# First query/key/value projections directly behind the bound, and a new order of the opening of a transformer layer on one core

## The chip, the core and the metric

One core of a Trainium2 chip runs the whole program. The metric is the device time in microseconds (us) from start to end of one execution. Five engines work side by side, each on its own list of instructions, and they meet only at semaphores: TensorE (PE in the rows, with its weight loads as PEld), VectorE (DVE), ScalarE (ACT), GpSimd (POOL), and SyncE (SP), which issues most transfers.

## The reference

The layer takes 16 sequences of 128 tokens with 256 features, and one condition vector per sequence. Cut to what matters:

```python
def ada_rms(x, t, w, tw):                      # "condition product": t @ tw.T
    n = x * rsqrt(mean(x*x, -1) + 1e-6)
    return n * (w * (1.0 + t @ tw.T))[:, None, :]

h = ada_rms(x, cond, ln1_w, ln1_tw)            # first condition product
q, k, v = h @ Wq.T, h @ Wk.T, h @ Wv.T         # 8 query heads of 32, 1 key/value head
q, k = rope(q), rope(k)
x = x + (softmax(q k^T / sqrt(32)) v) @ Wo.T
h = ada_rms(x, cond, ln2_w, ln2_tw)            # second condition product
out = x + (silu(h @ Wg.T) * (h @ Wu.T)) @ Wd.T # 1024 inner features
```

## The kernel before, in words

Sequences are handled one at a time (index `t`), and the gated product two at a time (index `m`, a pair). Every matrix product except the scores' own form runs in three passes, high part times high part, high times low and low times high, so most tiles exist as a `_hi` and a `_lo` copy: ScalarE writes the high part, VectorE or GpSimd the low one. For each sequence the path is: `norm1_high`/`norm1_low` (input times the condition factor), `project_qkv` on TensorE, `qkv_out` (ScalarE takes the values out and so releases the rest), `rope` and `rope_sum`, `qk_high`/`q_low`/`qk_low` (split of the rotated queries and keys), `turn_qk` (transposes), `k_out`/`q_out`, `scores`, `row_max`, `exps`, `turn_probs`, `p_high`/`p_low`, `context`, `context_sums`, `normalise`, `turn_context`, `c_high`/`c_low`, `project_out`, `residual`, `norm2`, `turn_x2`, `norm2_high`/`norm2_low`. For each pair of sequences 24 `mlp_piece`s follow, of six matmuls each; `tanh_of_pair`, `silu`, `gated`, `high_of_pair` and `low_of_pair` stand between their halves.

The order of the work on each engine is written out by hand. After an opening that covers sequences 0 to 4 and the first pair, a loop over `g` from 2 to 6 repeats one fixed pattern; an ending follows. The opening has work that the loop has not:

- Scale factors. A bound on the size of the projected values is found from the first condition product (`ada_scale(0)`, `ada_of(0)`, `bound_terms`, `bound_sum`, `unscales`); it enters `rstd1` through `qkv_scale`, on GpSimd (`scales`, `rstd1_of`). The other weights are scaled by bounds from their own products (`gram`, `gram_top`, `ada_top`, `spread_tops`, `inv_squares`, `mlp_scales`), after which `weight_high` and `weight_low` split 12 pieces of the weights (VectorE makes the high part of pieces 0 to 3). `mlp_piece(0, 0)` waits for `weight_low` 0 to 3 and for `norm2_low(1)`.
- Rotation tables: `rope_angles` on VectorE, then `rope_tables` on ScalarE, which needs the table of the sine (`load_sin`); `load_exp` brings that of the exponential.
- Filler. `first_warm(n)` and `keep_warm(n)` are n pairs of 128x256 matmuls on zeros whose result nobody reads. The page has 114 of them, 57 pairs.
- Transfers. SyncE issues the first half of the gate and up weights, then the second group of inputs (`xT_sb`, `x_sb` of sequences 2 and 3, `ld_xT` and `ld_x`), the second half of those weights (`gram(0)` waits for both halves), and the down weights. `norm1_high(2, 0, 1)` waits for `ld_xT`.

In the kernel before, TensorE runs `bound_sum`, five filler pairs (`before_qkv=5`), `project_qkv(0, 0)`, `project_qkv(1, 1)`, `ada_scale(1)`, five pairs, `turn_qk(0)`, four pairs, `scores(0)`, `gram(0)`. `project_qkv` waits for the low part of the input before its first matmul.

Of the kernel before, what the change touches and what calls it, by code (L numbers as in the profile page):

```python
# [64 lines left out]
SPARE = dict(before_ada=8, before_bound=3, before_qkv=5, before_turn=8, before_scores=4, before_probs=3, between=2, before_out=2, before_x2=2)  # L65
# [6 lines left out]
def layer_kernel(nc, x, xT, pos, inv_freq, ident, condT, tw, ln_w, wqkv, wo, wgu, wd, out):  # L72
    with ExitStack() as ctx:
# [214 lines left out]
        def _(pool):  # L288
# [3 lines left out]
            def rstd1_of(t, s):  # L292
# [8 lines left out]
                if isinstance(t, int) and t == 0:  # L301
                    pool.wait_ge(qkv_scale_done, 1)
                nc.gpsimd.tensor_tensor(rstd1[:, s:s + 1], raw_rstd1[:, s:s + 1], qkv_scale[:], ALU.mult).then_inc(rstd1_done, 1)

# [9 lines left out]

            def scales():
                pool.wait_ge(unscale_done, 1)
                nc.gpsimd.tensor_tensor(qkv_scale[:], unscale[:], minus_half[:], ALU.pow).then_inc(qkv_scale_done, 1)
# [52 lines left out]
            scales()  # L370
            rstd1_of(0, 0)
            rstd1_of(1, 1)
# [14 lines left out]
            qk_low(2)  # L387
# [3 lines left out]
            rstd1_of(4, 0)  # L391
            qk_low(3)
            split_v(3)
            rope_sum(4)
            rstd2_of(2, 0)
            qk_low(4)
            low_of_pair(0, 0)
            split_v(4)
            low_of_pair(0, 1)
            low_of_pair(0, 2)  # L400
            rstd1_of(5, 1)
# [32 lines left out]
        def _(act):  # L434
# [161 lines left out]
            square1(2, 0, 1)  # L596
            exps(0, 0)
            exps(0, 1)
            square1(3, 1, 1)
            p_high(0, 0)  # L600
            k_out(1)
            q_out(1)
            qkv_out(2, 0)
            weight_high(4)
            o_weight_high()
            norm1_high(3, 1, 1)
            p_high(0, 1)
            exps(1, 0)
            exps(1, 1)
            p_high(1, 0)  # L610
            weight_high(5)
            p_high(1, 1)
            c_high(0)
            weight_high(6)
            weight_high(7)
# [1016 lines left out]
```

## Time and profile before

| | us |
|---|---|
| median of 3 runs (lowest, highest) | 239.39 (239.37, 239.49) |
| the profiled execution's own time | 239.5 |
| its span, first to last instruction | 237.6 |
| TensorE busy in the span | 226.8 |
| VectorE | 187.3 |
| ScalarE | 174.6 |
| GpSimd | 101.6 |

The span is 1.9 us shorter than the execution's own time. Busy shares are means over an opening, a loop and an ending with different limits. A row of a timeline gives the start, the duration, engine, source line, operation and tiles; a bracket is the idle time of the engine just ahead of it, and what ended it. Matmuls overlap, so the sum of their durations says less than the distance of their starts.

### The profile page before, as it was taken

The page shows a single profiled execution, that of the slowest core. Times are in us where ns is not written, and L with a number is a line of the kernel's source. Part 1 is how long each engine was busy: PE and PEld are TensorE (multiplying, and loading weights), DVE is VectorE, ACT ScalarE, POOL GpSimd, SP SyncE. Part 2 cuts the span into 40 slices and gives each one's busy share as a digit, 9 for nine tenths or more (in the row PEclk, how much of TensorE's full clock was granted, in tenths as well). Part 3 has the DMA queues.
Part 4 walks back from the last instruction along what each step waited for, and adds up shares of the span by engine and source line. Part 5 has one row for each costly group of instructions (what it writes and reads, how often), then busy time and mean ns, then how long its engine had stood idle before and what let it go on. Part 6 is the DMA issues. An engine that isn't in the chain of part 4 may idle for free.

```text
span 237.6 us, 6591 instructions
## 1 busy us (share of the span) xinstructions
PE 226.8 (95%) x2338; PEld 194.7 (82%) x2338; DVE 187.3 (79%) x493; ACT 174.6 (73%) x472; POOL 101.6 (43%) x200
## 2 busy tenths in 40 slices
PE   7999879899989999999999999999999999999995
PEld 4788767777878889888888888888888888888884
DVE  2867999999987788779987898788877876885353
ACT  3959987898886879698868878787958793953341
POOL 0243472505664285507560656246542761134140
PEclk9999999999999999999999999999999999999999
DMA  6894435000001000100001000100010001000101
GB/s 194 273 400 161 153 93 175 3 0 4 1 3 44 3 0 4 46 3 0 3 3 44 1 4 3 46 0 3 1 47 4 0 3 44 3 0 1 47 1 47
DMA packets 6417, 11.08 MB, mean 47 GB/s; under 512 B 1136, under 2 KB 2032, under 8 KB 6256
## 3 DMA queue, kind: packets, MB, share of 16 engines
q1 hardware_dynamic: 5952, 10.32, 12.7%
q8 instruction: 19, 0.31, 0.5%
q10 hardware_dynamic: 432, 0.34, 0.4%
q14 instruction: 14, 0.11, 0.2%
HBM read 8.55 MB, written 2.10 MB: 45 GB/s over the span
## 4 chain that ended last, share of the span: by engine, by line
PE 66%; DVE 4%; issue 2%; ACT 2%; ACTq 0%
PE mlp_ps L737 16%; PE mlp_ps L738 15%; PE mlp_ps L739 15%; PE half_ps L844 4%; PE half_ps L853 3%; PE half_ps L835 3%; ACT probs L490 1%; PE bank_b L737 1%; PE bank_a L739 1%; PE bank_a L738 1%; PE bank_a L737 1%; PE mlp_ps L889 1%; PE bank_a L865 1%; PE bank_b L818 1%; PE bank_b L739 1%
## 5 line engine op out<-in xcount | busy, mean ns | idle before, releaser
L737 PE MATMUL mlp_ps<-h_hi,wgu_hi 128*128 128x256 f16 x256 | 70.0, 274 | 1.0 <-issue 0.8
L739 PE MATMUL mlp_ps<-h_hi,wgu_lo 128*128 128x256 f16 x256 | 69.8, 273 | 0.0
L738 PE MATMUL mlp_ps<-h_lo,wgu_hi 128*128 128x256 f16 x256 | 69.8, 273 | 0.0
L358 POOL TENSOR_TENSOR m_lo<-wgu_sb,m_hi 128x512 f16<-128x512 f32 x31 | 36.4, 1174 | 38.1 <-ACT m_hi L540 38.1
L490 ACT ACTIVATE probs<-half_ps,minus_max,unscale 128x128 f32<-128x128 f32 x120 | 45.0, 466 | 3.7 <-DVE minus_max L1198 3.6
L737 PE MATMUL mlp_ps<-wd_hi,m_hi 128*128 128x256 f16 x128 | 35.0, 274 | 0.3 <-POOL m_lo L358 0.3
L738 PE MATMUL mlp_ps<-wd_lo,m_hi 128*128 128x256 f16 x128 | 34.9, 273 | 0.0
L739 PE MATMUL mlp_ps<-wd_hi,m_lo 128*128 128x256 f16 x128 | 34.9, 273 | 0.0
L535 ACT ACTIVATE wgu_sb<-mlp_ps,gate_scale 128x512 f32<-128x512 f32 x32 | 21.9, 686 | 11.3 <-PE mlp_ps L739 11.3
L737 PEld LDWEIGHTS mlp_ps<-h_hi,wgu_hi 128*128 128x128 f16 x256 | 25.0, 98 | 6.3 <-issue 1.3
L1318 DVE SCALAR_TENSOR_TENSOR wgu_sb<-wgu_sb,mlp_ps 128x512 f32<-128x512 f32 x32 | 21.8, 680 | 7.7 <-ACT wgu_sb L535 7.7
L739 PEld LDWEIGHTS mlp_ps<-h_hi,wgu_lo 128*128 128x128 f16 x256 | 25.0, 98 | 2.9
L738 PEld LDWEIGHTS mlp_ps<-h_lo,wgu_hi 128*128 128x128 f16 x256 | 25.1, 98 | 2.3
L540 ACT ACTIVATE m_hi<-wgu_sb 128x512 f16<-128x512 f32 x32 | 20.1, 632 | 8.1 <-DVE wgu_sb L1325 8.1
L1203 DVE SCALAR_TENSOR_TENSOR pT_lo<-half_ps,pT_hi 128x512 f16<-128x512 f32 x30 | 20.3, 686 | 4.2 <-ACT pT_hi L497 4.2
L1195 DVE TENSOR_REDUCE raw_max<-half_ps 128x4 f32<-128x512 f32 x30 | 20.5, 684 | 3.6 <-PE half_ps L835 3.5
L1325 DVE SCALAR_TENSOR_TENSOR wgu_sb<-wgu_sb,mlp_ps 128x512 f32<-128x512 f32 x32 | 21.8, 680 | 0.3
L352 POOL TENSOR_TENSOR var<-ms,eps 128x1 f32<-128x1 f32 x16 | 3.3, 205 | 38.1 <-ACT junk L509 38.0
L844 PE MATMUL half_ps<-ident_sb,probs 128*128 128x128 f32 x120 | 18.4, 276 | 0.8 <-ACT probs L490 0.8
L744 PE MATMUL mlp_ps<-warm 128*128 128x256 f16 x114 | 17.9, 313 | 1.2 <-DVE warm L1405 1.2
L497 ACT ACTIVATE pT_hi<-half_ps 128x512 f16<-128x512 f32 x30 | 17.8, 599 | 0.2 <-PE half_ps L844 0.2
L339 POOL TENSOR_TENSOR roped<-rope_c,rope_s 128x288 f32<-128x288 f32 x14 | 12.0, 859 | 13.8 <-DVE rope_s L1174 13.6
(174 smaller groups left out, 542.5 us busy)
## 6 DMA issues: line engine op xcount, KB each, us to landing
wgu_sb<-in_wgu_dram SPq DMA_DIRECT2D x2, 1024.0 KB, 9.0
xT_sb<-in_xT_dram SPq DMA_DIRECT2D x7, 256.0 KB, 3.0
x_sb<-in_x_dram SPq DMA_DIRECT2D x7, 256.0 KB, 4.6
out_dram<-x_sb SPq DMA_DIRECT2D x7, 256.0 KB, 2.0
wd_sb<-in_wd_dram SPq DMA_DIRECT2D x1, 1024.0 KB, 11.9
tw_sb<-in_tw_dram SPq DMA_DIRECT2D x2, 256.0 KB, 3.6
wqkv_sb<-in_wqkv_dram ACTq DMA_DIRECT2D x1, 320.0 KB, 3.9
x_sb<-in_x_dram SPq DMA_DIRECT2D x2, 128.0 KB, 3.0
```

The lines of the kernel that those rows point to most:

```text
L358: nc.gpsimd.tensor_tensor(m_lo[:, 2 * q:2 * q + 2], act_m[q % 2], m_hi[:, 2 * q:2 * q + 2], ALU.subtract).then_inc(m_lo_done, 1)
L490: e = nc.scalar.activation(probs[:, h], head_bank(t, i)[:, (h % HH) * S:(h % HH + 1) * S], ACT.Exp, bias=minus_max[:, h:h + 1], scale=unsc ...
L535: nc.scalar.activation(th, mlp_ps[:, k:k + 2, 0], ACT.Tanh, scale=gate_scale[:]).then_inc(tanh_done, 1)
L540: nc.scalar.activation(m_hi[:, 2 * q:2 * q + 2], act_m[q % 2], ACT.Copy).then_inc(m_hi_done, 1)
L737: nc.tensor.matmul(out_ap, a_hi, b_hi, start=first, stop=False)
L738: nc.tensor.matmul(out_ap, a_hi, b_lo, start=False, stop=False)
L739: return nc.tensor.matmul(out_ap, a_lo, b_hi, start=False, stop=last)
L844: mm = nc.tensor.transpose(head_bank(t, i)[:, h * S:(h + 1) * S], probs[:, HH * i + h], ident_sb[:])
L1195: nc.vector.tensor_reduce(raw_max[:, half], head_bank(t, i).rearrange("p (h t) -> p h t", t=S), AX.X, ALU.max, negate=True).then_inc(raw_m ...
L1203: nc.vector.scalar_tensor_tensor(pT_lo[:, half], head_bank(t, i).rearrange("p (h t) -> p h t", t=S), P_SCALE, pT_hi[:, half], ALU.mult, AL ...
L1318: nc.vector.scalar_tensor_tensor(sg, th, 1.0, mlp_ps[:, k:k + 2, 0], ALU.add, ALU.mult).then_inc(gate_done, 1)
L1325: nc.vector.scalar_tensor_tensor(act_m[q % 2], sg, M_SCALE, mlp_ps[:, k:k + 2, 1], ALU.mult, ALU.mult).then_inc(m_done, 1)
```

## The change

- `before_qkv` (five filler pairs) goes. Behind `bound_sum` stands `first_project_qkv(0)`, a new function: it starts on the high part of the input, does both high-by-high matmuls, waits for `qkv_w_lo`, does both high-by-low, waits for the low part, and does the last two. Two pairs, `first_project_qkv(1)`, one pair, `ada_scale(1)` (the second condition product), one pair, and `turn_qk(0)` follow.
- GpSimd: `scales`, `rstd1_of(0, 0)` and `rstd1_of(1, 1)` become `first_rstd1`: two-column operations for both sequences, begun when both squares are there, ahead of the wait for the bound.
- ScalarE: `load_sin` is first of all; `square1(0)` goes behind the weight norms; `norm1_high(1)` goes behind `square1(1)` and `rope_tables`; `norm1_high(2)` goes ahead of `qkv_out(1)`, `k_out(0)`, `q_out(0)`; `norm1_high(3)` and `square1(2)` come earlier too.
- VectorE: `ada_of(1)` goes behind `q_low(0)`; `rope(2, 0)` and the context steps come earlier, the scales and weight steps later; `row_max(0, 1)` and `ada_top` go behind `gram_top(0)`.
- All four lists are in another order up to the start of the loop. The loop and the ending are the same, and so are SyncE's transfers. Filler pairs: 57 before, 59 after.

```diff
-SPARE = dict(before_ada=8, before_bound=3, before_qkv=5, before_turn=8, ...
+SPARE = dict(before_ada=8, before_bound=3, before_turn=8, ...
...
+            def first_rstd1():
+                pool.wait_ge(sq1_done, 2)
+                nc.gpsimd.tensor_tensor(var1[:], ms1[:], eps[:].broadcast_to([P, 2]), ALU.add).then_inc(var1_done, 2)
+                pool.wait_ge(var1_done, 2)
+                nc.gpsimd.tensor_tensor(raw_rstd1[:], var1[:], minus_half[:].broadcast_to([P, 2]), ALU.pow).then_inc(var1_done, 2)
+                pool.wait_ge(unscale_done, 1)
+                nc.gpsimd.tensor_tensor(qkv_scale[:], unscale[:], minus_half[:], ALU.pow).then_inc(qkv_scale_done, 1)
+                pool.wait_ge(var1_done, 4)
+                pool.wait_ge(qkv_scale_done, 1)
+                nc.gpsimd.tensor_tensor(rstd1[:], raw_rstd1[:], qkv_scale[:].broadcast_to([P, 2]), ALU.mult).then_inc(rstd1_done, 2)
...
-            scales()
-            rstd1_of(0, 0)
-            rstd1_of(1, 1)
+            first_rstd1()
...
             split_v(1)
+            rope_sum(2)
             mlp_scales(0)
-            mlp_scales(1)
             rstd1_of(3, 1)
             split_v(2)
-            rope_sum(2)
             mlp_invs(0)
+            qk_low(2)
+            mlp_scales(1)
             o_unscales()
...
+            load_sin()
             qkv_weight_high()
+            qkv_weight_norms()
             square1(0, 0, None)
-            qkv_weight_norms()
-            load_sin()
             norm1_high(0, 0, None)
-            norm1_high(1, 1, None)
             square1(1, 1, None)
             rope_tables()
+            norm1_high(1, 1, None)
             qkv_out(0, 0)
             load_exp()
             qk_high(0)
+            norm1_high(2, 0, 1)
             qkv_out(1, 1)
             k_out(0)
             q_out(0)
-            norm1_high(2, 0, 1)
+            norm1_high(3, 1, 1)
+            square1(2, 0, 1)
             qk_high(1)
...
+            def first_project_qkv(t):
+                wait(pe, h_hi_done, t + 1)
+                for c in range(C):
+                    nc.tensor.matmul(qkv_bank(t)[:, 0:QKV], h_hi[:, t, c], wqkv_hi[:, c], start=(c == 0), stop=False)
+                pe.wait_ge(qkv_w_lo, 1)
+                for c in range(C):
+                    nc.tensor.matmul(qkv_bank(t)[:, 0:QKV], h_hi[:, t, c], wqkv_lo[:, c], start=False, stop=False)
+                wait(pe, h_lo_done, t + 1)
+                for c in range(C):
+                    mm = nc.tensor.matmul(qkv_bank(t)[:, 0:QKV], h_lo[:, t, c], wqkv_hi[:, c], start=False, stop=(c == C - 1))
+                mm.then_inc(qkv_mm, 1)
...
             bound_sum()
-            first_warm(SPARE["before_qkv"])
-            project_qkv(0, 0)
-            project_qkv(1, 1)
+            first_project_qkv(0)
+            keep_warm(2)
+            first_project_qkv(1)
+            keep_warm(1)
             ada_scale(1)
-            keep_warm(5)
+            keep_warm(1)
             turn_qk(0)
             keep_warm(4)
             scores(0)
             gram(0)
+            turn_qk(1)
+            turn_probs(0, 0)
             keep_warm(2)
-            turn_probs(0, 0)
-            turn_qk(1)
+            scores(1)
+            project_qkv(2, 0)
+            turn_probs(0, 1)
+            context(0, 0)
             spread_tops(0)
-            project_qkv(2, 0)
+            keep_warm(3)
+            turn_probs(1, 0)
+            keep_warm(2)
             gram(1)
-            scores(1)
+            context(0, 1)
...
             norm1_low(1, 1)
             rope(0, 0)
+            ident_half()
             rope_sum(0)
+            q_low(0)
             ada_of(1)
-            ident_half()
-            q_low(0)
             rope(1, 1)
+            norm1_low(2, 0)
             rope_sum(1)
-            ada_top()
             row_max(0, 0)
-            row_max(0, 1)
             q_low(1)
             gram_top(0)
-            norm1_low(2, 0)
-            inv_squares(0)
+            row_max(0, 1)
+            ada_top()
             p_low(0, 0)
-            weight_high(0)
-            weight_high(1)
-            gram_top(1)
             row_max(1, 0)
             row_max(1, 1)
+            rope(2, 0)
+            context_sums(0, 0)
+            inv_squares(0)
+            p_low(0, 1)
+            weight_high(0)
...
```

## Rows read from the trace of the kernel before

**Rows 1.** Busy time by stretch: start and end, length, then each engine; granted clock (PEclk).
```profile
8.00:25.00 17.00, 16.43 (x167) 14.17 (x166) 11.55 (x38) 13.70 (x41) 6.37 (x18) 1.00 0.78 280
25.00:65.00 40.00, 35.83 (x393) 29.31 (x388) 39.09 (x106) 33.89 (x90) 17.66 (x34) 1.00 0.18 55
45.00:75.00 30.00, 28.06 (x305) 23.81 (x303) 28.74 (x74) 23.62 (x64) 15.02 (x29) 1.00 0.01 2
```

**Rows 2.** The chain that ended last: where it leaves VectorE for TensorE.
```profile
72.08 0.61 DVE h_lo L1247 x2
72.73 0.28 PE mlp_ps L737
```

**Rows 3.** Timeline of TensorE: start, duration, operation; bracket: idle time before.
```profile
9.76 2.29 PE L744 MATMUL mlp_ps<-warm 128*128 128x256 f16 x10
11.71 0.62 PE L737 MATMUL bank_a<-wqkv_hi,h_hi 128*128 128x320 f32 x1
...
13.19 0.47 PE L739 MATMUL bank_a<-wqkv_hi,h_lo 128*128 128x320 f32 x1
...
14.35 0.31 PE L739 MATMUL mlp_ps<-wqkv_hi,h_lo 128*128 128x320 f32 x1
...
15.30 1.25 PE L744 MATMUL mlp_ps<-warm 128*128 128x256 f16 x10
16.70 0.28 PE L813 MATMUL bank_a<-ident,k_hl 128*128 128x128 f16 x2
...
18.01 0.62 PE L835 MATMUL half_ps<-k_st,q_st 64*128 64x128 f16 x16
...
18.86 2.00 PE L776 MATMUL bank_b<-wgu_sb 128*128 128x128 bf16 x32
...
35.62 0.28 PE L737 MATMUL bank_b<-wo_hi,cT_hi 128*128 128x256 f16 x1 [0.95 <-DVE cT_lo L1226]
...
44.46 0.27 PE L737 MATMUL mlp_ps<-h_hi,wgu_hi 128*128 128x256 f16 x1 [0.80 <-issue]
```

**Rows 4.** Timeline of ScalarE, its first 18 us.
```profile
7.44 1.28 ACT L553 ACT_TABLE_LOAD   x1
...
8.84 1.26 ACT L459 ACTIVATE h_hi<-xT_sb,ada 128x128 fp32r<-128x128 f32 x4
...
10.41 0.40 ACT L546 ACTIVATE sin_t<-probs 128x256 f32<-128x256 f32 x1
...
17.30 0.59 ACT L484 ACTIVATE q_st<-bank_b 128x512 f16<-128x512 f16 x1
```

**Rows 5.** Timeline of VectorE.
```profile
8.03 0.38 DVE L1377 TENSOR_SCALAR ada<-half_ps,lnw_sb 128x16 f32<-128x16 f32 x2
...
14.01 0.52 DVE L1170 SCALAR_TENSOR_TENSOR rope_c<-bank_a,rstd,cos_t 128x288 f32<-128x288 f32 x1 [3.06 <-ACT v_sb L467]
...
24.79 0.88 DVE L1256 TENSOR_SCALAR wgu_hi<-wgu_sb,mlp_scale 128x512 f16<-128x512 f32 x2 [0.47 <-POOL mlp_scale L326]
...
34.09 0.75 DVE L1263 SCALAR_TENSOR_TENSOR wgu_lo<-wgu_sb,mlp_scale,wgu_hi 128x512 f16<-128x512 f32 x1
...
64.30 1.68 DVE L1263 SCALAR_TENSOR_TENSOR wd_lo<-wd_sb,mlp_scale,wd_hi 128x512 f16<-128x512 f32 x1
...
69.50 0.52 DVE L1170 SCALAR_TENSOR_TENSOR rope_c<-bank_a,rstd,cos_t 128x288 f32<-128x288 f32 x1 [0.70 <-ACT v_sb L467]
```

**Rows 6.** Timeline of GpSimd.
```profile
10.59 0.56 POOL L317 TENSOR_TENSOR qkv_scale<-unscale,minus_half 128x1 f32<-128x1 f32 x1 [9.14 <-DVE unscale L1394]
```

**Rows 7.** SyncE's queue: issues at 7.19 and 8.31 us.
```profile
7.19 0.61 SPq L254 DMA_DIRECT2D xT_sb<-in_xT_dram  x1
...
8.31 0.61 SPq L270 DMA_DIRECT2D wgu_sb<-in_wgu_dram  x1
```

**Rows 8.** Transfers issued in 7.1:7.3 and 8.3:8.4: size, us from issue to landing.
```profile
xT_sb<-in_xT_dram SPq DMA_DIRECT2D x1, 256.0 KB, 7.9
...
wgu_sb<-in_wgu_dram SPq DMA_DIRECT2D x1, 1024.0 KB, 10.1
```

More of the change, by code:

```diff
@@ L621, in _ @@
             square2(1, 1)
-            square1(4, 0, 2)
+            qkv_out(3, 1)
+            weight_high(8)
             norm2_high(0)
             exps(2, 0)
-            qkv_out(3, 1)
-            exps(2, 1)
             norm2_high(1)
             p_high(2, 0)
+            exps(2, 1)
+            weight_high(9)
             p_high(2, 1)
             qk_high(3)
-            weight_high(8)
-            norm1_high(4, 0, 2)
+            tanh_of_pair(0, 0)
             k_out(3)
             q_out(3)
-            tanh_of_pair(0, 0)
+            weight_high(10)
             norm1_high(5, 1, 2)
-            weight_high(9)
             c_high(2)
+            weight_high(11)
             square1(5, 1, 2)
+            tanh_of_pair(0, 1)
             exps(3, 0)
             qkv_out(4, 0)
+            square2(2, 0)
             exps(3, 1)
             p_high(3, 0)
-            square2(2, 0)
-            tanh_of_pair(0, 1)
+            qk_high(4)
             p_high(3, 1)
-            qk_high(4)
+            high_of_pair(0, 0)
+            norm2_high(2)
             tanh_of_pair(0, 2)
-            high_of_pair(0, 0)
+            k_out(4)
+            q_out(4)
             high_of_pair(0, 1)
-            k_out(4)
-            norm2_high(2)
-            q_out(4)
-            weight_high(10)
-            c_high(3)
-            weight_high(11)
             tanh_of_pair(0, 3)
             high_of_pair(0, 2)
+            c_high(3)
             exps(4, 0)
@@ L1030, in _ @@
             project_out(3, True)
-            mlp_piece(0, 17, True)
             mlp_piece(0, 18, True)
@@ L1473, in _ @@
             normalise(2, 0)
+            silu(0, 0)
             normalise(2, 1)
-            weight_low(4)
-            weight_low(5)
-            weight_low(6)
+            weight_low(8)
+            gated(0, 0)
             norm1_low(4, 0)
+            c_low(2)
             row_max(3, 0)
-            c_low(2)
+            weight_low(9)
+            residual(2)
             row_max(3, 1)
-            silu(0, 0)
-            weight_low(7)
-            gated(0, 0)
-            residual(2)
+            norm1_low(5, 1)
             rope(4, 0)
-            weight_low(8)
+            silu(0, 1)
+            gated(0, 1)
+            norm2(2, 0)
             p_low(3, 0)
-            silu(0, 1)
             p_low(3, 1)
             context_sums(3, 0)
-            gated(0, 1)
-            norm2(2, 0)
-            weight_low(9)
+            norm2_low(2)
+            silu(0, 2)
             context_sums(3, 1)
@@ L1497, in _ @@
             normalise(3, 1)
-            silu(0, 2)
-            norm2_low(2)
             gated(0, 2)
@@ L1502, in _ @@
             c_low(3)
+            row_max(4, 1)
+            residual(3)
             weight_low(10)
-            norm1_low(5, 1)
-            weight_low(11)
-            residual(3)
-            row_max(4, 1)
             silu(0, 3)
             gated(0, 3)
+            weight_low(11)
             norm2(3, 1)
```

152 lines of the change are left out of this document (73 added, 79 removed).

## The prediction, made before the changed kernel had run

> **What bounds the kernel now.** I read the busy time by stretch first. From 25 to 65 us VectorE works 39.09 of 40.00 us, TensorE 35.83, a good part of it filler [rows 1]. Ahead of that, from 8 to 25 us, VectorE works only 11.55 of 17.00 us, so it stands idle for 5.45 us; TensorE's 16.43 us there hold filler too. From 45 to 75 us TensorE idles 30.00 - 28.06 = 1.94 us [rows 1]. The chain that ended last says the same: it runs on VectorE up to the low parts of the second normalisation at 72.08 us and enters TensorE at 72.73 us, where pair 1's gated product begins [rows 2]; from there the loop keeps TensorE full to the end. So the number to find is how much earlier that product begins. The loop and the ending are unchanged and give back nothing. In the opening VectorE's list is the bound, and its work is the same in both kernels: it can only finish sooner by idling less. Its largest gap is the 3.06 us ahead of `rope(0, 0)` at 14.01 us [rows 5]. A second look went to what opens that gap: TensorE has 10 filler matmuls at 9.76 us and begins the first projection at 11.71 us [rows 3].
>
> **Part 1, the first projection.** The filler in front is gone, so project 0 begins where the filler did, at 9.76 instead of 11.71 us: 1.95 us [rows 3]. Its last matmul started at 13.19 and took 0.47 us, so it ended at 13.66, and now at 11.71 us. Its inputs must be there. The condition factor is done at 8.03 + 0.38 = 8.41 us [rows 5]. ScalarE began `norm1_high(0)` at 8.84 us, behind a table load at 7.44 us of 1.28 us and its small call [rows 4]. With `load_sin` first, that load takes the place of the one ahead of the weight split, while the engine waits for data, and ScalarE is free at 8.41 us: 0.4 us sooner. The high part of sequence 0 is then ready at about 9.1 us (1.26 us for four such calls, so 0.65 for two). I price the load itself at nothing on the path, as it now lies under the wait for the weights; uncovered it would cost its 1.28 us.
>
> The Trainium skill, "ScalarE: Activation LUTs", section "What ACT_TABLE_LOAD costs", counts about 1.28 us for the load and about 1.38 us more for a drain with every switch. In the trace the load takes 1.28 us, and the high part begins 8.84 - 7.44 = 1.40 us behind its start, so no such drain shows [rows 4]. With the drain one would book 2.7 us as saved, but the wait for the condition factor at 8.41 us would cap the gain at 0.4 us all the same.
>
> **Part 2, what is late next.** ScalarE now does square 1 (about 0.5 us) and the four table calls (the first at 10.41 us with 0.40 us [rows 4]; about 1.5 us for four) ahead of `norm1_high(1)`: 9.1 + 0.5 + 1.5 = 11.0, and 11.65 us with its two calls. `qkv_out(0)` is queued behind it, and so begins at about 11.7 us, just when project 0 ends. The scale factor is no obstacle: the bound's power begins at 10.59 us and takes 0.56 us [rows 6]; one short product behind it gives `rstd1` at about 11.4 us. On VectorE `norm1_low(1)` stands ahead of `rope(0, 0)`, and ends 0.6 us behind the high part, at 12.2 us. So `rope(0, 0)` starts at 12.2 instead of 14.01 us: 1.8 us sooner, not 1.95 [rows 5]. `ident_half` now sits in front of `rope_sum(0)`: plus 0.15 us. The turn of sequence 0, at 16.70 us before [rows 3], comes to about 15.1 us. TensorE is ready just then: two pairs to 12.6 us, project 1 to about 14.1, `ada_scale(1)` and two pairs to 15.1.
>
> **Part 3, the moved ScalarE step meets a transfer.** `norm1_high(2)` now stands ahead of `qkv_out(1)`, `k_out(0)` and `q_out(0)`. It waits for a transfer issued at 7.19 us that lands 7.9 us later, at 15.1 us [rows 7, 8]; ScalarE is there at 14.5. So it runs from 15.1 to 15.8; `qkv_out(1)` ends at 16.05, `k_out(0)` at 16.35, `q_out(0)` at 16.85 us. Before, `q_out(0)` ended at 17.30 + 0.59 = 17.89 us [rows 4]. Of the 1.8 us only 1.0 reaches `scores(0)`, 16.9 instead of 18.01 us [rows 3]. Queued behind the wait are `rope(1, 1)` (16.05) and the query rows.
>
> **Part 4, the second transfer.** `gram(0)` needs the weights issued at 8.31 us, landing 10.1 us later, at 18.4 us [rows 7, 8]. Before, its matmuls began at 18.6 us and ended at 20.86; now they run from 18.45 to about 20.55 us. That is 0.2 to 0.3 us of gain left on TensorE, and `turn_qk(1)`, `turn_probs(0, 0)` and VectorE's `gram_top(0)` are queued behind it. `gram_top(0)` stands ahead of `row_max(0, 1)`, so VectorE, done with `q_low(1)` at 19.35 us, idles 1.2 us that it had used for `row_max(0, 1)`.
>
> **Part 5, the sum on VectorE.** Its gaps from 8 us on, in the new order: 0.7 (high part of 1), 0.5 (rotated queries), 0.2 (`ada_of(1)`), 0.65 (`qkv_out(1)`), 1.2 (`gram_top(0)`), and 0.35 at 27.6 us, where `weight_high(0)` waits for a scale that comes some 2.8 us later than the one at 24.79 us [rows 5], since `spread_tops(0)` now follows the first context. Together 3.6 us, plus 0.3 for gaps too small to follow, against 5.45: 1.5 us ahead. I followed the four lists on by their waits, with durations of the same calls. `weight_high(0)` then starts at 27.6, `c_low(1)` at 35.2, the second `norm2_low` ends at 44.0 us. The first gated matmul goes from 44.46 [rows 3] to 44.05 us; VectorE is ahead of it by one weight piece more, 0.75 us [rows 5]: 1.15 us in work done. Behind it the 0.70 us gap ahead of `rope(5, 1)` [rows 5] closes, as project 5 comes sooner. That gives 1.85 us if nothing new stalls; a new order with some 20 handovers always has some. I take off a quarter, 0.45 us, by the 0.91 us that VectorE idled from 25 to 65 us in the order before [rows 1], half of it. The forecast is 1.4 us less. From the execution's own 239.5 us: 238.1 us; from the median of 239.39, 238.0. I take 238.1.
>
> **Parts at nothing.** Two-column powers in `first_rstd1` save GpSimd 0.7 us that nobody waits for. Filler goes from 57 to 59 pairs: at 0.25 us a pair or less [rows 3] all of it lies where TensorE would wait, up to 44 us; if none of the extra had cover, 0.5 us. The bounds for the whole: at best the start of the gated product moves 0.4 us and TensorE loses all its 1.94 us of idling [rows 1], 2.3 us; at worst the new order idles 0.91 us twice over and gives it back, with no gain from the 0.70 us, about 0.3 us.
>
> **Rivals.** *A: only the start is kept (239.0 us, 0.2).* The two transfers at 15.1 and 18.4 us hold, and the later weight scales bunch the weight splits, so that TensorE meets the first gated piece no earlier than 44.4 us; only 0.5 us is left. For it: of 1.95 us at 11.71 us only 0.25 is left behind `gram(0)`. Against: VectorE's work is moved, not lost. *B: everything fits (237.3, 0.15).* TensorE's idling from 45 to 75 us vanishes: 2.2 us.
>
> *C, on the other side: the clock (240.4 us, 0.13).* The granted clock reads 1.00 in every stretch, but filler took 2.29 us for 10 matmuls at 9.76 us and 1.25 at 15.30 us, and a 320-column matmul 0.47 at 13.19 and 0.31 at 14.35 us [rows 3]: 1.2 and then 2.4 GHz. The engine had worked without a gap from 9.76 us. Now it does the same with projections in place of filler, so I expect the rise at the same time; project 1 runs mostly below it, at some 0.3 us, which is in the sum. But ahead of `scores(0)` and `gram(0)` there are new gaps of 0.5 and 0.9 us. If the clock stays low or falls there, `gram(0)` with its 2.00 us [rows 3] takes 4.1 and ends at 22.6 us, with VectorE waiting behind it: 2.1 us lost plus 0.3 on the turns, against 1.4 gained, so 1.0 slower. It decides from 1.4 us on. Against it: a gap of 0.95 us at 35.62 us was followed by 0.28 us for 256 columns, full speed [rows 3].
>
> The Trainium skill, "TensorE: Matmul & The Clock Gate", section "Why this matters for your kernels", asks for steady work ahead of the matmuls and against long pauses between bursts. It speaks against removing filler ahead of the first projection; in this trace the projections are such work themselves.
>
> *D: VectorE and GpSimd side by side (240.0 us, 0.07).* One weight split took 1.68 us beside GpSimd, against 0.75 alone [rows 5]. If the new order sets two more of these side by side, 1.9 us go: more than the gain.
>
> **How the numbers follow.** Forecast 0.45, A 0.2, B 0.15, C 0.13, D 0.07. A measurement of this kernel can tell about 0.2%, 0.5 us, from no change. Faster: forecast, B, and part of A (its 239.0 lies at that bound): 0.45 + 0.15 + 0.11 = 0.71. Within 0.2%: the rest of A and half of D: 0.13. Slower: C and the other half of D, 0.16. The range leaves out less than 2 in 10: from 236.9 (best bound 2.3 us, and a little) to 240.0 us, past A and up to D; C lies outside.
>
> **What would show it.** `rope(0, 0)` at 12.2 us; `scores(0)` at 16.9 us; `gram(0)` from 18.4 us; a VectorE gap of 1.2 us ahead of `gram_top(0)`; `weight_high(0)` at 27.6 us; first gated matmul at 44.0, pair 1's at 71.3 us in place of 72.73. Wrong would be: a filler matmul of 0.2 us spacing behind 16 us (C), VectorE idle above 2 us from 25 to 65 us (A), or several weight splits above 1 us (D).

## The result, and the profile after

| | before | after |
|---|---|---|
| median, us (lowest, highest) | 239.38 (239.34, 239.49), 4 runs | 237.64 (237.60, 238.15), 4 runs |
| profiled execution, us | 239.5 | 238.15 |
| its span, us | 237.6 | 236.4 |
| TensorE's first gated matmul, us | 44.46 | 44.06 |
| the first of pair 1, us | 72.73 | 71.45 |

The ratio is 0.9924, with a 95% interval of 0.9909 to 0.9939: 1.74 us less, where 1.3 had been forecast (238.1 against 239.39). The profiled execution is the slowest of the four and gives 1.35 us. Why it differs from the other three by 0.5 us is one of the questions below.

The rows that answer to [rows 3] are these, in the timeline of TensorE after.

```profile
9.85 0.88 PE L798 MATMUL bank_a<-wqkv_hi,h_hi 128*128 128x320 f32 x2
10.53 0.73 PE L801 MATMUL bank_a<-wqkv_lo,h_hi 128*128 128x320 f32 x2
11.06 0.73 PE L804 MATMUL bank_a<-wqkv_hi,h_lo 128*128 128x320 f32 x2
11.60 1.08 PE L748 MATMUL mlp_ps<-warm 128*128 128x256 f16 x4
...
14.94 0.28 PE L828 MATMUL bank_a<-ident,k_hl 128*128 128x128 f16 x2
...
16.68 0.62 PE L850 MATMUL half_ps<-k_st,q_st 64*128 64x128 f16 x16 [0.35 <-issue]
18.48 0.39 PE L777 MATMUL bank_b<-wo_sb 128*128 128x128 bf16 x4 [1.18 <-DMA wgu_sb<-in_wgu_dram]
18.71 2.00 PE L780 MATMUL bank_b<-wgu_sb 128*128 128x128 bf16 x32
...
44.06 0.27 PE L741 MATMUL mlp_ps<-h_hi,wgu_hi 128*128 128x256 f16 x1 [0.52 <-issue]
```

The projection starts 1.86 us sooner (9.85 against 11.71), the scores 1.33 us sooner (16.68 against 18.01), and `gram(0)`'s 32 long matmuls only 0.15 us sooner (18.71 against 18.86). In front of them now stands a wait of 1.18 us for a transfer. Most of the start's gain ends there.

VectorE after, against [rows 5]:

```profile
11.72 0.61 DVE L1179 SCALAR_TENSOR_TENSOR h_lo<-xT_sb,ada,h_hi 128x128 fp32r<-128x128 f32 x2 [1.20 <-ACT h_hi L463]
12.26 0.51 DVE L1190 SCALAR_TENSOR_TENSOR rope_c<-bank_a,rstd,cos_t 128x288 f32<-128x288 f32 x1
...
20.74 0.42 DVE L1302 TENSOR_REDUCE tops<-bank_b 128x2 f32<-128x256 f32 x1 [1.74 <-PE bank_b L780]
...
27.76 0.49 DVE L1276 TENSOR_SCALAR wgu_hi<-wgu_sb,mlp_scale 128x512 f16<-128x512 f32 x1 [0.46 <-POOL mlp_scale L332]
...
65.29 0.74 DVE L1283 SCALAR_TENSOR_TENSOR wd_lo<-wd_sb,mlp_scale,wd_hi 128x512 f16<-128x512 f32 x1
...
67.27 0.74 DVE L1283 SCALAR_TENSOR_TENSOR wd_lo<-wd_sb,mlp_scale,wd_hi 128x512 f16<-128x512 f32 x1
```

Two things are to be seen here: the gaps of 1.20 and 1.74 us on an engine that I called the bound, and the last two weight pieces, at 0.74 us each where one of them had taken 1.68 before [rows 5].

Busy time by stretch after (the same columns and stretches as [rows 1]):

```profile
8.00:25.00 17.00, 14.90 (x154) 12.68 (x153) 12.54 (x41) 14.29 (x42) 4.80 (x14) 1.00 0.78 280
25.00:65.00 40.00, 37.28 (x404) 30.92 (x404) 38.28 (x105) 33.74 (x88) 19.66 (x38) 1.00 0.18 55
45.00:75.00 30.00, 29.07 (x320) 24.83 (x318) 27.97 (x75) 24.13 (x67) 15.24 (x31) 1.00 0.03 11
```

VectorE idles 4.46 us from 8 to 25 us, against 5.45; TensorE idles 0.93 us from 45 to 75 us, against 1.94. From 71.45 us on TensorE runs as before, 1.28 us sooner, to the end. Of these 1.28 us, 0.40 lie ahead of the first gated matmul and 0.88 between it and that of pair 1: that stretch took 28.27 us before and 27.39 after. What VectorE did in it, up to the last low parts of the normalisation, is the third column of numbers here, before (first line) and after:

```profile
44.46:72.08 27.62, 25.78 (x272) 21.78 (x273) 26.58 (x65) 23.19 (x63) 13.03 (x23) 1.00 0.01 2
44.06:70.80 26.74, 25.86 (x274) 22.04 (x275) 25.78 (x64) 23.12 (x63) 13.03 (x25) 1.00 0.01 2
```

Its idle time is 27.62 - 26.58 = 1.04 us before and 0.96 after; its working time is 0.80 us less.

### The profile page after: what moved, and what is told of

It is laid out like the page before. It is cut to its first block, busy times and chain, and to the rows that moved or that the text cites. A ratio compares the mean times of both kernels' runs of the same rounds, so it can differ in the third digit from the quotient of the medians.

```text
span 236.4 us, 6595 instructions
## 1 busy us (share of the span) xinstructions
PE 226.4 (96%) x2342; PEld 194.7 (82%) x2342; DVE 186.8 (79%) x493; ACT 174.3 (74%) x471; POOL 100.3 (42%) x197
## 4 chain that ended last, share of the span: by engine, by line
PE 70%; DVE 10%; issue 3%; ACT 1%; POOL 0%; DVEq 0%; ACTq 0%
PE mlp_ps L741 17%; PE mlp_ps L742 16%; PE mlp_ps L743 16%; PE half_ps L859 4%; PE half_ps L850 3%; PE half_ps L868 3%; PE bank_b L741 2%; DVE pT_lo L1223 2%; PE bank_a L741 1%; PE bank_a L743 1%; PE bank_a L742 1%; DVE raw_max L1215 1%; PE bank_a L880 1%; PE bank_b L743 1%; DVE wgu_lo L1283 1%
## 5 line engine op out<-in xcount | busy, mean ns | idle before, releaser
L748 PE MATMUL mlp_ps<-warm 128*128 128x256 f16 x118 | 18.6, 305 | 1.2 <-DVE warm L1425 1.2
L859 PE MATMUL half_ps<-ident_sb,probs 128*128 128x128 f32 x120 | 18.2, 274 | 0.5 <-ACT probs L494 0.4
L345 POOL TENSOR_TENSOR roped<-rope_c,rope_s 128x288 f32<-128x288 f32 x14 | 11.2, 797 | 11.4 <-DVE rope_s L1194 11.4
```

The lines of the kernel that those rows point to most:

```text
L859: mm = nc.tensor.transpose(head_bank(t, i)[:, h * S:(h + 1) * S], probs[:, HH * i + h], ident_sb[:])
```

## The experiments

Twelve runs followed, eleven of them of new kernels. The table has the marks that all the profiles share, read from TensorE's timeline; the text gives the times. "Stretch" is from the first gated matmul to that of pair 1.

| kernel | `gram(0)` starts | its 32 matmuls | first gated | stretch |
|---|---|---|---|---|
| before | 18.63 | 2.00 | 44.46 | 28.27 |
| after | 18.48 | 2.00 | 44.06 | 27.39 |
| after, once more | 17.42 | 2.00 | 43.37 | 27.39 |
| before, without the five filler pairs | 18.39 | 2.00 | 44.06 | 28.28 |
| after, with the five pairs | 17.87 | 2.00 | 43.85 | 27.39 |
| after, row maximum ahead | 18.33 | 2.00 | 43.91 | 27.38 |
| after, no filler ahead of the turns | 17.81 | 3.62 | 45.63 | 27.41 |
| after, `norm1_high(2)` back | 18.59 | 2.00 | 44.18 | 27.40 |
| after, weights ahead of inputs | 16.91 | 2.00 | 44.16 | 27.41 |
| after, old order from 44 us | 18.61 | 3.10 | 46.66 | 28.16 |
| weights first, short queue | 16.99 | 2.00 | 43.18 | 27.40 |
| after, filler ahead of `gram(0)` | 18.64 | 2.00 | 44.23 | 27.40 |
| before, new order from 44 us | 18.90 | 2.00 | 44.80 | 28.12 |
| before, last weight piece late | 18.63 | 2.00 | 44.54 | 26.89 |

### 1. The changed kernel once more

No edit.

> The changed kernel once more, in the same rounds as the three others, as their common base. Its four earlier times were 238.15 (the profiled one) and 237.60 to 237.67 us. Theory: the gain of 1.7 us is that of VectorE's list in the opening, so 237.6 us and a ratio of 0.9926 again; the profile should show the first gated matmul near 44.06 us and pair 1's near 71.4 us. If the 0.5 us between its runs is something in the opening (the moment at which TensorE's clock rises), a profile of a 237.6 us run shows a row of the opening moved by about 0.5 us against the first profile.

Measured: 237.73 us (236.77 to 238.22, six runs), ratio 0.9930 (0.9912 to 0.9949). The profiled execution took 237.57 us. Its rows of TensorE differ from those above in one place that counts:

```profile
13.44 0.73 PE L804 MATMUL mlp_ps<-wqkv_hi,h_lo 128*128 128x320 f32 x2
...
16.86 0.62 PE L850 MATMUL half_ps<-k_st,q_st 64*128 64x128 f16 x16
17.42 0.40 PE L777 MATMUL bank_b<-wo_sb 128*128 128x128 bf16 x4
17.66 2.00 PE L780 MATMUL bank_b<-wgu_sb 128*128 128x128 bf16 x32
```

The second projection's last pair took 0.73 us for two matmuls here and 0.45 in the first profile, so the clock rose later, and the scores came 0.18 us later. But the second half of the weights landed 7.7 us behind its issue at 8.84 us, so at 16.5 us; in the first profile it was 9.8 us behind 8.39, so 18.2 us. `gram(0)` began right behind the scores, 1.06 us sooner than in the first profile, and the first gated matmul came 0.69 us sooner. So between these two executions the difference (0.58 us) is the landing of a transfer, not the clock, which I had suspected. The kernel before can't use an early landing: its scores begin at 18.01 us and its `gram(0)` stands behind them at 18.6 us. In the profile of experiment 12, which has the same opening, the weights landed at 8.36 + 9.2 = 17.6 us and `gram(0)` still began at 18.63.

### 2. The start alone: five filler pairs out of the kernel before

```diff
-            first_warm(SPARE["before_qkv"])
             project_qkv(0, 0)
```

> The kernel before with its five filler pairs ahead of the first projection taken out, and nothing else: the start alone. Theory (the transfer that gram(0) waits for, landing at 18.4 us, is a wall): the first rope starts at about 12.4 instead of 14.0 us, but gram(0) starts no sooner than 18.4, so only 0.2 to 0.4 us are left: 239.0 to 239.2 us. Rival (the start is the gain): 1.5 us or more are kept, 237.9 us or less.

Measured: 240.43 us (238.31 to 241.21, twelve runs), ratio 1.0021 (0.9996 to 1.0045). Neither theory had this. Five executions took 238.3 to 239.2 us: two at the wall's 239.0 to 239.2, three up to 0.7 us below it, none at the rival's 237.9 or less. Seven took 240.4 to 241.2 us, six of them with a mean granted clock of 0.979; no profile shows one of these. The profiled execution (239.12 us) is of the first group, and in it TensorE waits for the weights:

```profile
18.39 0.39 PE L773 MATMUL bank_b<-wo_sb 128*128 128x128 bf16 x4 [0.63 <-DMA wgu_sb<-in_wgu_dram]
```

Taking filler out alone gains 0.4 us at the first gated matmul in this profile; over half of the executions are slower than the kernel before.

### 3. Five filler pairs put back into the changed kernel

```diff
             bound_sum()
+            keep_warm(5)
             first_project_qkv(0)
```

> The changed kernel with five filler pairs put back between the bound's sum and the first projection. Theory (the wall at 18.4 us hides it): the first rope moves from 12.26 to about 14.1 us, scores(0) from 16.68 to about 17.8 us, gram(0) stays at 18.5 us, the exponentials of the first half end some 0.5 to 0.9 us later and hold the next transposes by that; 237.8 to 238.4 us. Rival (the start is the gain): 1.3 to 1.9 us are lost, 239.0 us or more.

Measured: 238.48 us (237.95 to 238.92, seven runs), ratio 0.9964 (0.9950 to 0.9978), 0.75 us above the kernel of experiment 1 in the same rounds. That is just above the range of the wall and well below that of the rival. In its profile the first projection begins at 11.52 us, 1.67 us later than in the first profile after, but the scores only 0.64 us later, and the weights had landed (8.28 + 9.2 = 17.5 us) before `gram(0)` was reached:

```profile
17.32 0.62 PE L850 MATMUL half_ps<-k_st,q_st 64*128 64x128 f16 x16
17.87 0.41 PE L777 MATMUL bank_b<-wo_sb 128*128 128x128 bf16 x4
```

So the five pairs cost 0.75 us, less than half of what they move the start by. That they cost nothing where the transfer lands late, and something where it lands early, is my reading; no profile of this kernel with a late landing was taken.

### 4. The idle VectorE given something to do

```diff
             q_low(1)
-            gram_top(0)
             row_max(0, 1)
             ada_top()
+            gram_top(0)
```

> The changed kernel with VectorE's row_max(0, 1) and ada_top ahead of gram_top(0), where VectorE idles 1.74 us behind q_low(1). Theory (VectorE's idling in the opening is what counts): 1.15 us of work goes into that gap, and VectorE is that much ahead; the end moves by 0.4 to 1.0 us, as TensorE has 0.9 us of idling left from 45 to 75 us: 236.7 to 237.2 us. Rival (from 25 us on the chain through transposes, exponentials and TensorE sets the pace, not the amount of VectorE's work): less than 0.2 us, 237.5 us.

Measured: 237.63 us (236.85 to 239.54, ten runs), ratio 0.9923 (0.9901 to 0.9945): no difference from experiment 1. The first gated matmul is 25.58 us behind `gram(0)`, as in the first profile after. Filling a gap on the busiest engine brought nothing. What follows the gap (`p_low(0, 0)`, `row_max(1, 0)`) waits for transposes and scores that stand behind `gram(0)` on TensorE, so the idling only moved: the gap ahead of `gram_top(0)` shrank to 0.24 us, and a new one stands ahead of `p_low(0, 0)`.

```profile
22.10 0.69 DVE L1223 SCALAR_TENSOR_TENSOR pT_lo<-half_ps,pT_hi 128x512 f16<-128x512 f32 x1 [1.08 <-ACT pT_hi L501]
```

Here the rival is right, and the core of my reading of this part is not.

### 5. No filler between the first projection and the scores

```diff
             first_project_qkv(0)
-            keep_warm(2)
             first_project_qkv(1)
-            keep_warm(1)
             ada_scale(1)
-            keep_warm(1)
             turn_qk(0)
-            keep_warm(4)
             scores(0)
```

> The changed kernel without its eight filler pairs between the first projection and scores(0). In the run with the filler out of the kernel before, five of twelve executions took 238.3 to 239.2 us and seven 240.4 to 241.2 us, most of these with a lower mean granted clock (0.979). Theory (the second group is the late rise of TensorE's clock): without filler there are gaps of 0.5 us and more from 11.6 us on, so two groups again, one at 237.6 and one 1.5 to 2 us above, at 239.2 or more, with gram(0)'s 32 matmuls at some 3.7 us in a profile of that group. Rival (the filler lies only in waits and does nothing): one group at 237.6 us.

Measured: 240.45 us (239.01 to 241.90, twelve runs), ratio 1.0045 (1.0024 to 1.0065): 2.7 us above the changed kernel, and slower than the kernel before. There are not two groups; all twelve lie above 239.0 us. TensorE in its profile:

```profile
16.40 1.04 PE L850 MATMUL half_ps<-k_st,q_st 64*128 64x128 f16 x16 [0.73 <-ACT q_st L488]
17.81 0.58 PE L777 MATMUL bank_b<-wo_sb 128*128 128x128 bf16 x4 [0.37 <-DMA wgu_sb<-in_wgu_dram]
18.19 3.62 PE L780 MATMUL bank_b<-wgu_sb 128*128 128x128 bf16 x32
```

The same scores that take 0.62 us above take 1.04, the same 32 matmuls 3.62 instead of 2.00: by these durations TensorE still ran at the lower of its two levels, 1.2 GHz, at 18 to 21 us, though the granted clock of the rows reads 1.00 there. It had worked 0.60 to 0.66 us of each of the three microseconds before 18 us. Everything behind `gram(0)` came later. The eight filler pairs, whose result nobody reads, are worth 2.7 us. The Trainium skill, "TensorE: Matmul & The Clock Gate", section "Why this matters for your kernels", says that steady work is what brings the higher clock; this run agrees, with 1.62 us lost on one group of matmuls when the filler was gone.

### 6. `norm1_high(2)` back behind `q_out(0)`

```diff
             qk_high(0)
-            norm1_high(2, 0, 1)
             qkv_out(1, 1)
             k_out(0)
             q_out(0)
+            norm1_high(2, 0, 1)
             norm1_high(3, 1, 1)
```

> The changed kernel with ScalarE's norm1_high(2) back behind q_out(0), so that nothing waits for the input transfer ahead of it. Theory (the weights' transfer is the wall): scores(0) starts 0.5 us sooner, at about 16.2 us, gram(0) when its transfer has landed, and the time stays within 0.2 us of 237.7. Rival (the wait for the input transfer is what holds the opening): 0.5 us less.

Measured: 238.14 us (237.24 to 239.88, ten runs), ratio 0.9946 (0.9927 to 0.9965). The scores came at 16.10 us instead of 16.68, and the wait for the weights grew in return; the time lies 0.2 us above the range of the wall and on the other side from the rival. The interval overlaps that of the changed kernel, so nothing is gained and perhaps 0.4 us lost; what that loss would come from is open.

```profile
16.10 0.62 PE L850 MATMUL half_ps<-k_st,q_st 64*128 64x128 f16 x16
18.59 0.39 PE L777 MATMUL bank_b<-wo_sb 128*128 128x128 bf16 x4 [1.86 <-DMA wgu_sb<-in_wgu_dram]
```

### 7. Weights ahead of the second group of inputs

```diff
-                if i == 0:
-                    load_group(1)
+            load_group(1)
             sp.dma_start(wd_sb[:], wd).then_inc(ld_wd, 16)
...
             qk_high(0)
-            norm1_high(2, 0, 1)
             qkv_out(1, 1)
             k_out(0)
             q_out(0)
+            qk_high(1)
+            exps(0, 0)
+            norm1_high(2, 0, 1)
             norm1_high(3, 1, 1)
             square1(2, 0, 1)
-            qk_high(1)
-            exps(0, 0)
             k_out(1)
...
```

VectorE's `norm1_low(2, 0)` goes behind `gram_top(0)`, and `row_max(0, 1)` and `ada_top` ahead of it.

> The changed kernel with SyncE's order changed: both halves of the gate and up weights ahead of the second group of inputs. ScalarE's norm1_high(2), (3) and square1(2) move behind exps(0, 0), VectorE's norm1_low(2) behind gram_top(0), and row_max(0, 1) and ada_top ahead of it, so that nothing early waits for the inputs. The transfer lands 1.1 us sooner or more, at 16.5 to 17.4 us. Theory (gram(0)'s transfer is a wall that moves everything behind it one for one): gram(0) starts at about 17.0 us, the first gated matmul 25.6 to 26 us later, 42.8 us, and the time is 0.9 to 1.5 us less than the changed kernel's, 236.3 to 236.9. Rival (another chain takes over at once, such as the keys of sequence 1): less than 0.4 us.

Measured: 238.27 us (237.67 to 240.88, twelve runs), ratio 0.9959 (0.9934 to 0.9985); two executions, both with a mean granted clock of 0.979, took 240.7 and 240.9 us. `gram(0)` started at 16.91 us, 1.57 sooner than in the first profile after, and the first gated matmul came at 44.16: nothing was left. The wall was gone and another chain took over at once. TensorE's next gap names it:

```profile
21.96 0.62 PE L849 MATMUL mlp_ps<-k_st,q_st 64*128 64x128 f16 x16 [1.31 <-ACT q_st L487]
```

My own order had put three calls that need the late inputs ahead of the keys and queries of sequence 1 on ScalarE.

### 8. The same with a short queue on ScalarE

The edit is shown against the kernel of experiment 7.

```diff
             qk_high(1)
+            norm1_high(2, 0, 1)
             exps(0, 0)
-            norm1_high(2, 0, 1)
-            norm1_high(3, 1, 1)
-            square1(2, 0, 1)
             k_out(1)
             q_out(1)
             p_high(0, 0)
+            square1(2, 0, 1)
             exps(0, 1)
...
             exps(1, 1)
+            norm1_high(3, 1, 1)
             p_high(1, 1)
```

> As weights_before_inputs, in which gram(0) started at 16.91 us but scores(1) only at 21.96, behind ScalarE's q_out(1), with TensorE idle for 1.31 us: three moved calls (norm1_high(2), norm1_high(3), square1(2), 1.8 us) stood ahead of k_out(1) and q_out(1). Now norm1_high(2) goes ahead of exps(0, 0), square1(2) behind p_high(0, 0), norm1_high(3) behind exps(1, 1). Theory (ScalarE's queue took the place of the transfer): scores(1) starts at about 20.6 us against 21.87 in the changed kernel, VectorE's row_max(1, 0) about 0.8 us sooner than at 22.86, and the time is 0.6 to 1.0 us below the changed kernel's 237.7: 236.7 to 237.1. Rival (a further chain holds it): 237.5 us or more.

Measured: 237.30 us (237.21 to 237.51, six runs), ratio 0.9909 (0.9891 to 0.9928). The scores of sequence 1 begin at 20.67 us, the first gated matmul at 43.18.

```profile
16.99 0.40 PE L776 MATMUL bank_b<-wo_sb 128*128 128x128 bf16 x4
17.23 2.00 PE L779 MATMUL bank_b<-wgu_sb 128*128 128x128 bf16 x32
...
20.67 0.62 PE L849 MATMUL mlp_ps<-k_st,q_st 64*128 64x128 f16 x16
```

This is the fastest median of the study, though its interval overlaps that of the changed kernel, and its gain of 0.3 to 0.4 us on it falls short of the 0.6 to 1.0 expected. Its spread is 0.3 us in six executions, where the changed kernel had 1.45 in experiment 1. That the weights in front bring this is not shown: they stand in front in experiment 7 too, whose spread was 3.2 us.

### 9. Filler in the gap ahead of `gram(0)`

```diff
             scores(0)
+            keep_warm(4)
             gram(0)
```

> The changed kernel with four filler pairs (0.9 us) between scores(0) and gram(0), in the gap of 1.18 us in which TensorE waits for the weights. In one profile of a kernel with this same opening the granted clock fell to 0.50 behind that gap and gram(0)'s 32 matmuls took 3.10 instead of 2.00 us (241.48 us). Theory (the clock falls behind that gap in about one execution in ten): the median moves by 0.0 to 0.3 us up, since the landing varies from 17.4 to 18.5 us and the filler can delay an early one, and no execution lies more than 1 us above the median. Rival (the fall has nothing to do with the gap): outliers of 239.5 us and more stay.

Measured: 238.10 us (237.17 to 239.18, eight runs), ratio 0.9934 (0.9911 to 0.9958). Inconclusive: one execution lies 1.08 us above the median, and the changed kernel itself had no outlier in ten. In the profile (238.38 us) the weights had landed at 8.63 + 7.9 = 16.5 us, and `gram(0)` stood behind the filler until 18.64 us: the filler can hold back an early landing. What stands is the fall of the clock that led to this run, in the profile of experiment 10, whose opening is the changed kernel's. By 1 us stretches (TensorE busy, granted clock, transfers), at 17, 19 and 20 us:

```profile
17.00:18.00 1.00, 0.42 (x16) 1.00 1.00 414
...
19.00:20.00 1.00, 1.00 (x16) 0.71 0.64 238
20.00:21.00 1.00, 1.00 (x13) 0.50 0.06 25
```

### 10. The old order behind the first gated matmul

The changed kernel up to `norm2_low(1)`; from there to the loop the four lists of the kernel before. At its head on TensorE:

```diff
             keep_warm(5)
+            turn_probs(2, 1)
             mlp_piece(0, 0, True)
             context(2, 0)
-            turn_probs(2, 1)
             mlp_piece(0, 1, True)
...
```

> The changed kernel up to the first gated matmul, and from there to the loop the four lists of the kernel before (without weight_low(4), weight_high(8) and norm1_high(4), which are done by then). From the first gated matmul to pair 1's it took 28.27 us before and 27.39 us after. Theory A (VectorE's lead of one weight piece, 0.75 us, brings this): the old order with the lead takes about 27.5 us, and the time stays within 0.3 us of 237.7. Theory B (the order of this stretch itself brings it, by closing TensorE's gaps): 28.1 us or more, 238.4 us or more.

Measured: 239.27 us (238.76 to 241.48, twelve runs), ratio 1.0003 (0.9984 to 1.0023): the whole gain is gone. The stretch took 28.16 us. The profiled execution is the one in which the clock fell (241.48 us), but at 44 us and later it was back at 1.00. So the lead of one weight piece that VectorE brings is not enough; theory B. The weight piece of 1.68 us is back in this profile, at 66.38 us. Part of the loss is the seam itself: `turn_probs(2, 1)` stands ahead of the first gated matmul and waits 0.99 us for exponentials.

### 11. The new order put behind the old opening

The kernel before up to `norm2_low(1)`, then the changed kernel's lists, with the three steps that this opening lacks at their head.

```diff
             norm2_low(1)
             p_low(2, 0)
+            weight_low(4)
+            weight_low(5)
+            weight_low(6)
+            weight_low(7)
+            mlp_unscales()
             p_low(2, 1)
...
```

> The kernel before up to norm2_low(1), and from the first gated matmul to the loop the four lists of the changed kernel (with weight_low(4), weight_high(8) and norm1_high(4) put at their head, since the opening before has not done them). Theory (the order of this stretch closes TensorE's gaps; old_order_from_44 took 28.16 us for it, the changed kernel 27.39): the stretch takes 27.4 us and at most the 0.75 us of the extra weight piece more, so 238.5 to 239.2 us. Rival (the stretch is only as good as the lead that VectorE brings into it): 28.2 us, 239.4 us.

Measured: 239.29 us (239.07 to 240.13, twelve runs), ratio 0.9996 (0.9982 to 1.0009); the stretch took 28.12 us. The time lies between the two ranges, the stretch close to the rival's 28.2 us, and that speaks against the order by itself as experiment 10 spoke for it. The two agree only if two amounts are at work: this stretch is 0.73 us longer than the changed kernel's 27.39, the price of the weight piece that it has to make up. TensorE waits that much longer behind VectorE's weight pieces, 1.20 us here (first row) against 0.48 in the changed kernel (second row):

```profile
49.50 0.19 PE L853 MATMUL half_ps<-v_parts,pT_hi 128*128 128x65 f16 x1 [1.20 <-DVE pT_lo L1203]
...
48.03 0.19 PE L868 MATMUL half_ps<-v_parts,pT_hi 128*128 128x65 f16 x1 [0.48 <-DVE pT_lo L1223]
```

What the order itself gains must then be of a like size. The next run looked for it.

### 12. One line moved in the kernel before

```diff
             norm1_low(5, 1)
-            weight_low(11)
             residual(3)
             row_max(4, 1)
             silu(0, 3)
             gated(0, 3)
+            weight_low(11)
             norm2(3, 1)
```

> The kernel before with one line moved: VectorE's weight_low(11), which takes 1.68 us at 64.30 us in its trace while GpSimd's low_of_pair runs from 64.27 us (other such pieces take 0.74), goes behind gated(0, 3), where the changed kernel has it. Theory (that overlap is the 0.9 us by which the stretch from the first gated matmul to pair 1's is shorter in the changed kernel, 27.39 against 28.27 us): the piece takes 0.75 us, the stretch some 27.4 us, and the time is 0.6 to 1.0 us below before: 238.5 to 238.8. Rival (the piece only fills time in which VectorE would wait for the loop's next input anyway, and the order of the whole stretch brings it): the stretch stays above 28.0 us, 239.3 us.

Measured: 238.24 us (237.80 to 238.33, five runs), ratio 0.9945 (0.9930 to 0.9959). VectorE in its profile:

```profile
64.39 0.48 DVE L1233 SCALAR_TENSOR_TENSOR x_sb<-bank_b,o_unscale,x_sb 128x256 f32<-128x256 f32 x1
...
66.96 0.74 DVE L1263 SCALAR_TENSOR_TENSOR wd_lo<-wd_sb,mlp_scale,wd_hi 128x512 f16<-128x512 f32 x1
...
68.20 0.52 DVE L1170 SCALAR_TENSOR_TENSOR rope_c<-bank_a,rstd,cos_t 128x288 f32<-128x288 f32 x1 [0.23 <-ACT v_sb L467]
```

and GpSimd, where the call that had run beside the piece keeps its place:

```profile
64.36 1.16 POOL L358 TENSOR_TENSOR m_lo<-wgu_sb,m_hi 128x512 f16<-128x512 f32 x1 [2.10 <-ACT m_hi L540]
```

The piece takes 0.74 us instead of 1.68, `rope(5, 1)` starts at 68.20 instead of 69.50 us, and pair 1 at 71.43 us, as early as in the first profile of the whole change (71.45). One moved line is worth 1.16 us between the medians, where the whole change has 1.74; between the profiles it is 1.30 us.

The run changes two things at once, the piece's duration and its place. In the kernel before, `residual(3)` and `row_max(4, 1)` stood behind the piece, and ScalarE's exponentials waited for that maximum; they began at 67.27 us.

```profile
66.29 0.68 DVE L1195 TENSOR_REDUCE raw_max<-half_ps 128x4 f32<-128x512 f32 x1
...
64.79 0.68 DVE L1195 TENSOR_REDUCE raw_max<-half_ps 128x4 f32<-128x512 f32 x1
```

The first row is before, the second is this run, where the exponentials begin at 65.95 us, 1.32 us sooner. The duration alone can account for 1.68 - 0.74 = 0.94 us of that. The other 0.38, an estimate by the difference, is the place: even a piece of 0.74 us would have stood ahead of the maximum. No run parts the two.

The stretch is 26.89 us here and 27.39 in the changed kernel. So behind the first gated matmul the old order with this one line moved is 0.50 us shorter than the new order, and the new opening is sooner there by about as much (44.06 against 44.54 us). The new opening with this order behind it was not run.

## Why the prediction came out as it did

**The start, parts 1 to 4: right, to a fifth of a microsecond, but for two gaps.** Forecast and found: `rope(0, 0)` 12.2 and 12.26 us, the turn 15.1 and 14.94, the scores 16.9 and 16.68, `gram(0)` 18.45 and 18.48. VectorE's gap ahead of `gram_top(0)` was put at 1.2 and was 1.74 us, as the steps ahead of it ran 0.35 us sooner than I had laid them and `gram(0)` ended 0.2 us later; the gap ahead of `norm1_low(1)` was put at 0.7 and was 1.20. That the second transfer is a wall where it lands late is shown by the waits of 1.18 and 1.86 us for it, and by scores that come 0.58 us sooner and bring nothing (6). What the prediction lacked is that the landing moves from execution to execution, from 16.5 to 18.2 us in the two profiles of the changed kernel. The old opening could not use the early ones; the new one can. It is probably the part of the gain that one profile of each kernel does not show.

**The sum, part 5: the forecast of 1.4 us stands against 1.35 in the profiled executions and 1.74 between the medians.** `weight_high(0)` came at 27.76 us (27.6 forecast), the first gated matmul at 44.06 (44.05), pair 1's at 71.45 (71.3). The discount for stalls, 0.45 us off a replay that gave 1.85, was 0.57 us in the profile. But the reason that I gave for the sum is only half right, and that the sum fits so well is in part luck. I wrote that VectorE's work "is the same in both kernels: it can only finish sooner by idling less". Ahead of the first gated matmul it did idle less. Behind it, where 0.88 of the 1.28 us come from, VectorE idled only 0.08 us less and worked 0.80 us less. And experiment 4 put 1.15 us of work into its largest gap and gained nothing: up to 22 us the pace is set by `gram(0)` on TensorE and what follows it.

**The term that was in my rows and not in my sum.** [rows 5] had the weight piece of 1.68 us beside one of 0.75. I used it for rival D, as a cost that the new order might bring, and did not see that the new order takes away the one that was there. Moving that piece is the largest single part: 1.16 us by itself in experiment 12, of which the overlap can be at most 0.94. It lies on the same path as the 0.70 us gap ahead of `rope(5, 1)`, which I booked as closing "as project 5 comes sooner"; it closes to 0.23 us when this one line moves. The replay gave each call its normal duration, and so left the overlap out without saying so; that is why it could come near the right time for a reason that it did not name.

**The lead of one weight piece: right in size for the new order only.** I booked 0.75 us for it. Experiment 11 measured what its lack costs there, 28.12 - 27.39 = 0.73 us. With the old order the lead shortened the stretch by only 0.11 us (28.16 against 28.27, experiment 10), with a seam of its own in that kernel.

**Parts at nothing.** I wrote that if none of the extra filler had cover it would cost 0.5 us, and looked at filler as a cost only. What filler gives is larger: without the eight pairs ahead of the scores the kernel is 2.7 us slower (5). The two extra pairs were not tried by themselves.

**Rival A and B** did not come. A had 44.4 us or later for the first gated matmul, it was 44.06; B wanted TensorE's idling from 45 to 75 us to vanish, and 0.93 us of it stayed. **Rival C** is a true mechanism that this kernel avoids: its price was put at 2.1 us on `gram(0)`, and experiment 5 shows 1.62 us on the same matmuls. No execution of the changed kernel, ten in all, was slow enough to have met it; a kernel with the same opening met it in the one of its twelve executions that was profiled (10). **Rival D**: no weight split above 1 us was left, so the overlap acted in the other direction. The new order has a smaller one of its own, of 0.42 us on a short call at 46.71 us.

**The sum in the end.** One line, 1.16 us (12), and the start, 0.75 us (3), give 1.9 us against 1.74 measured. They were measured in different kernels, and the new order behind 44 us gives 0.50 us back against the order of experiment 12, so this is a check of size and no proof that they add.

## What to carry to other kernels

Look in the longest engine's timeline for a call that takes twice as long as its like, and at what the engine beside it does at that moment; moving that one call was worth two thirds of a new order of everything here. A gain at the start survives only up to the first wait whose releaser did not move, so list transfers with their landing before adding up engine time, and remember that a transfer's landing varies while a queue's order does not. Filler matmuls are to be judged by the duration of the real matmuls behind them, never as idle time saved.

## What the runs showed of the hardware

- A VectorE call with two operands in SBUF (128x512) took 1.68 us when GpSimd ran a 1.16 us call that had started 0.03 us ahead of it, and 0.74 us elsewhere. It was so in all three profiles in which the piece kept its old place (before, experiments 2 and 10), and in none in which it had moved. The Trainium skill, "GPSIMD Engine Reference", section "1. Specifications", says that GpSimd shares its way to SBUF with such VectorE calls; the trace agrees, with 0.94 us.
- In these profiles the one that starts later loses. In the profile before, a like piece started 0.17 us ahead of a like GpSimd call; the piece took 0.75 us, and the GpSimd call 1.60 instead of 1.16:

```profile
58.75 0.75 DVE L1263 SCALAR_TENSOR_TENSOR wd_lo<-wd_sb,mlp_scale,wd_hi 128x512 f16<-128x512 f32 x1
...
58.92 1.60 POOL L358 TENSOR_TENSOR m_lo<-wgu_sb,m_hi 128x512 f16<-128x512 f32 x1 [0.81 <-ACT m_hi L540]
...
64.27 1.16 POOL L358 TENSOR_TENSOR m_lo<-wgu_sb,m_hi 128x512 f16<-128x512 f32 x1 [2.10 <-ACT m_hi L540]
```

  A short call can lose too: in the changed kernel `y_scale` (128x1) took 0.58 us at 46.71, behind a GpSimd call of 0.67 us from 46.60, and 0.16 us in the kernel before.
- The granted clock of the rows can miss a low stretch. In the first two profiles it reads 1.00 from 8 to 13 us while a 320-column matmul took 0.47 us [rows 3]; in the profile of experiment 1 it reads 0.50 for the same kind of rows. The duration of a matmul is the safer sign.
- The moment of the rise varies: the last projection pair took 0.45 us in one execution of the changed kernel and 0.73 in another, whose scores came 0.18 us later. In the kernel before, over the rounds of all experiments, the 44 executions with a mean granted clock of 0.999 or more have a median of 239.28 us, and the 37 with 0.986 or less 239.78.
